# The transposed scores of the first attention as four products of 32 keys

### Which function is being tuned?

```python
attn = jnp.einsum('bhnd,bhmd->bhnm', q, k) * scale
attn = jax.nn.softmax(attn, axis=-1)
out = jnp.einsum('bhnm,bhmd->bhnd', attn, v)
```

### Which lines change?

In `score`, the one product of 128 keys by 512 queries becomes four products, each of 32 of the keys with the same 512 queries. Each is written to 32 partitions of the same bank, in the column tile that begins there. The semaphore is raised by the last of the four. What is computed is the same; nothing else in the kernel is touched.

```diff
                 rows = slice(0, SROWS + 2 if h < 2 else P)
-                nc.tensor.matmul(bank[:, :], KS[u // UNITS % 2][rows, h, j * P:(j + 1) * P], QS[u % 4][rows, h, :],
-                                 start=True, stop=True).then_inc(st_ready, 1)
+                for k in range(0, P, DP):
+                    ins = nc.tensor.matmul(bank[k:k + DP, :], KS[u // UNITS % 2][rows, h, j * P + k:j * P + k + DP], QS[u % 4][rows, h, :],
+                                           start=True, stop=True, tile_position=(0, k), skip_group_check=True)
+                ins.then_inc(st_ready, 1)
```

### What does the profiler show before the change?

How to read it: one execution, slowest core, us unless ns; L and a number is a source line. 1 busy time by engine, 2 the same in 40 slices (tenths; PEclk the granted TensorE clock), 3 DMA queues, 4 the chain that set the end, 5 groups by cost and what they waited for, 6 DMA issues and landing times. The chain is left out here.

```text
span 3444.9 us, 53972 instructions
## 1 busy us (share of the span) xinstructions
PE 3123.0 (91%) x19282; PEld 1274.0 (37%) x19282; DVE 2605.6 (76%) x5080; ACT 2311.7 (67%) x4177; POOL 226.8 (7%) x661
## 2 busy tenths in 40 slices
PE   9669999999999999997995599989888998898988
PEld 6412222222222222223773244444444444444343
DVE  7678888888888888882774686868677777767445
ACT  3237777777777777776552367676767777676755
POOL 0220000000000000001664000000000000000000
PEclk9869999999999999999998699999999999999999
DMA  5520101010101010000235888888888888887321
GB/s 186 166 77 10 41 10 41 10 41 10 41 10 41 10 41 10 10 1 1 80 105 167 280 272 276 269 278 274 269 275 266 283 269 276 269 279 256 119 75 37
DMA packets 340298, 467.99 MB, mean 136 GB/s; under 512 B 28256, under 2 KB 314944, under 8 KB 337472
## 3 DMA queue, kind: packets, MB, share of 16 engines
q1 hardware_dynamic: 339456, 462.97, 41.3%
q10 hardware_dynamic: 576, 1.57, 0.2%
HBM read 249.18 MB, written 214.70 MB: 135 GB/s over the span
## 5 line engine op out<-in xcount | busy, mean ns | idle before, releaser
L571 DVE TENSOR_REDUCE b_MX<-b_pS 128x2 f32<-128x1024 f32 x1024 | 1207.3, 1220 | 178.7 <-PE b_pS L462 174.3
L554 ACT ACTIVATE b_PT<-b_pST 128x512 f32<-128x512 f32 x2048 | 1058.7, 602 | 284.7 <-PE b_pST L490 284.7
L490 PE MATMUL b_pST<-b_QS,b_KS 98*128 98x512 bf16 (+1 forms) x2048 | 623.2, 386 | 6.9 <-ACT b_PT L554 6.8
L502 PE MATMUL b_pO<-b_PT,b_V 128*32 128x512 f32 x4096 | 546.6, 606 | 0.1
L1000 DVE TENSOR_REDUCE f_MX<-f_pS 128x1 f32<-128x512 f32 (+3 forms) x896 | 472.3, 582 | 97.0 <-PE f_pS L870 95.0
L963 ACT ACTIVATE f_PT<-f_pST 128x768 f32<-128x768 f32 (+3 forms) x480 | 340.1, 718 | 303.1 <-PE f_pST L908 300.2
L966 ACT ACTIVATE f_PT<-f_pST 128x1024 f32<-128x1024 f32 (+2 forms) x448 | 371.0, 865 | 82.6 <-PE f_pST L896 81.2
L490 PEld LDWEIGHTS b_pST<-b_QS,b_KS 98*128 98x128 bf16 (+1 forms) x2048 | 157.3, 97 | 639.2 <-ACT b_PT L554 517.9
L462 PE MATMUL b_pS<-b_KS,b_QS 64*128 64x512 bf16 x2048 | 336.4, 395 | 43.7 <-DVE b_MX L571 20.6
L1006 DVE CUSTOM_DVE_ANT_0 f_BD<-f_pS,f_BD 128x384 f32<-128x384 f32 (+2 forms) x512 | 256.1, 529 | 144.6 <-PE f_pS L876 122.8
L870 PE MATMUL f_pS<-f_KS,f_QS 96*128 96x512 bf16 (+3 forms) x896 | 278.4, 353 | 55.7 <-DVE f_RB L996 28.5
(11 more groups left out here) (184 smaller groups left out, 2722.5 us busy)
## 6 DMA issues: line engine op xcount, KB each, us to landing
f_BD<-RS SPq DMA_DIRECT2D x128, 768.0 KB, 5.3
PS<-f_BD SPq DMA_DIRECT2D x112, 768.0 KB, 5.8
RS<-f_RB SPq DMA_DIRECT2D x128, 512.0 KB, 6.2
f_REL<-PS SPq DMA_DIRECT2D x128, 512.0 KB, 8.6
QKS<-a_PARTS SPq DMA_DIRECT2D x32, 384.0 KB, 4.4
b_QS<-QKS SPq DMA_DIRECT2D x384, 32.0 KB, 2.1
QKS<-m_PARTS SPq DMA_DIRECT2D x32, 384.0 KB, 4.4
f_QS<-QKS SPq DMA_DIRECT2D x192, 64.0 KB, 5.5
```

The lines of the kernel that those rows point to most:

```text
L490: nc.tensor.matmul(bank[:, :], KS[u // UNITS % 2][rows, h, j * P:(j + 1) * P], QS[u % 4][rows, h, :], start=True, stop=True).then_inc(st_r ...
L502: ins = nc.tensor.matmul(pO[DP * h:DP * (h + 1), :], V[pair % 2][:, j, DP * h:DP * (h + 1)], PT[s % PTS][:, h, :], start=(j == 0), stop=(j ...
L554: nc.scalar.activation(PT[s % PTS][:, h, :], pST[n % ST_BANKS][:, :], ACT.Exp).then_inc(st_taken, 1)
L571: nc.vector.tensor_reduce(part, pS[n % S_TILES][:, :, :], AX_X, ALU.max).then_inc(item_taken, 1)
```

### What were the times without the change?

| what | before |
|---|---|
| median of three runs | 3450.85 us (3445.11 to 3455.65) |
| the profiled execution | 3446.7 us, span 3444.9 us |
| PE (TensorE matmul) busy | 3123.0 us, 91% |
| DVE (VectorE) busy | 2605.6 us, 76% |
| ACT (ScalarE) busy | 2311.7 us, 67% |
| from 600 to 1000 us, in the first attention: PE, DVE, ACT busy | 399.11, 356.55, 317.76 us of 400 |
| TensorE's granted clock in that stretch | 1.00 |

### Faster or slower?

The kernel now needs 1.6% less time.

The changed kernel took 3395.95 us in the median of four runs (3393.51 to 3398.88), the kernel before 3452.34 us beside it: a ratio of 0.984, 95% interval 0.9825 to 0.9849, some 56 us faster. The profiled execution after has a span of 3397.1 us; in the first attention TensorE's granted clock is 1.00 as before.

The account below looks back on a forecast made before the run. TensorE was taken to set the pace in the first attention: 0.23 us saved a round, about half lost waiting for VectorE, so 512 rounds by 0.1 us is 51 us, giving 3400 us, range 3345 to 3470.

Parts of the forecast that it names:

- Which term falls away: TensorE's round, first attention: two of four passages, 0.115 us each, fall away between scores and values, saving 0.23 us.
- That the quarters run at once: Scores, first attention: a score's four quarter products run at once like the four value products, giving a 2.40 us TensorE round.
- The strongest case against: bf16 quarters overlap less well, a score takes 0.1 us more: about 3540 us; chance of slower 0.23.
- The stagger that the sum allowed for: Between the quarters of a score: a little stagger makes TensorE's round 2.44 us instead of 2.40.
- That half is lost to VectorE: First attention: TensorE, 0.2 us earlier, waits for VectorE's reductions; about half the gain is kept, 0.1 us a round.
- 512 by 0.1 us: First attention: 512 rounds each keep 0.1 us, 51 us in all, giving 3400 us.
- a direction for the loss and a bound: VectorE does not follow TensorE that far; its reductions alone leave at most some 0.3 us a step.

### Why was the prediction right?

The main cause: TensorE lost about 0.12 us each time it went from scores to values or back, a passage; with the scores in the values' column tiles both of these passages are gone from seven steps in eight and one from the others, and waiting for VectorE takes back about half of what that saves. The 512 steps of the first attention, from the first exponential to the last, shrank from 1387.7 to 1335.6 us, by 52 us. The medians of the whole kernel differ by 56 us, the two traced executions, whose spans are 3444.9 and 3397.1 us, by 47.8.

- *Which term falls away.* The forecast took 0.115 us for each of four passages in a round (scores, items, score of head 3, values), and two of them as saved. Right: score 3 to values went from 0.33 to 0.22 us from start to start, values to the next scores from 0.99 to 0.86; the items, with a row tiling of their own, show no saving (0.54 us unhindered, 0.55 before).
- *That it needs the same column tiles, not the split.* With every score split in two of 64 keys, so that the tiles were not those of the values, both passages came back and the kernel took 3466 us, 14 more than before. With only the score of head 3 split in four of 32, the one passage that then joins products of like tiles was saved (0.22 us), the other was not (0.97), and the kernel took 3424 us: half the gain for a quarter of the split. So the saving sits at the border between scores and values. The change of type at that border, from bf16 to f32, stands in the changed kernel as before and so is not what a passage costs.
- *What a passage is.* The prediction did not say. The trace shows what goes with it: before, the weights of the values and of the scores behind them were loaded only as their products began; after, 0.21 and 0.43 us ahead, under the product still running. The Trainium skill, "TensorE: Matmul & The Clock Gate", Part 3, The mechanism, says that a weight load overlaps running products only where the row groups differ, and, a few lines before, also where it goes to the background weight buffer. The trace contradicts the first, since the values use 128 rows, the scores 98 or 128, all starting at row 0, and the loads overlap; it fits the second, though no row shows where a load goes. In the stretches read of these traces the loads at that border ran ahead where the neighbours had the same column tiles, and only there. Whether the late load is the cost itself, or goes along with something else that TensorE does when the tiles change, was not separated.
- *That the quarters run at once.* The strongest case against was that four bf16 quarters, with four times the loads, would overlap less well and cost 0.1 us a score. They cost nothing that can be seen: twelve quarters take 0.76 us, like three whole products. The stagger that the sum allowed for, 0.04 us a round, did not come either; a round in which TensorE waits for no one takes 2.38 us, where 2.40 to 2.44 was forecast.
- *That half is lost to VectorE.* Forecast: a TensorE 0.2 us faster waits for the reduction of the second item, a wait in one round postpones the next, so 0.1 us a round stays. Measured: a step fell from 2.686 to 2.582 us, with rounds of 2.38 and 2.63 us mostly in turn. With the reductions halved in both versions, the work of TensorE and ScalarE the same in count and shape, the steps of the changed kernel took 61 us less and those of the kernel before 8 us less: the passages were worth 105.5 us, 0.206 a step, and 52 of that was kept. The wait for VectorE is therefore where the other half went, not ScalarE or the number of small products. Why it is half can be read from VectorE's idle time: before, some 0.26 us in most rounds; after, 0.27 us in every second one, with four reductions in a row between.

So 512 by 0.1 us gave 3400 us, and 3395.95 was measured. The mechanism was right, but that the figure came so near is in part luck. The prediction gave a direction for the loss and a bound, not a sum that yields half. It also took all 512 steps as alike, and they are not: the rounds with a turn of maxima or outputs, one in eight, gained next to nothing (3.03 us before, 3.02 after), while the others gained 0.116 instead of 0.1 (2.639 to 2.523 us in the mean). The two misses cancel.

### What carries over to other kernels?

Where TensorE alternates between products, compare starts: if one product behind another of its kind costs less than one behind a different kind, the difference is the passage. Here it went when the neighbours were written in the same column tiles, even though that made four instructions of one. Then ask at once who follows: an engine with two buffers that ends just in time can take back part of what the faster one gains, here half, and a control in which its work is halved in both versions tells how much.

### What did the runs show that was not expected?

- Four times as many products and weight loads for the scores (8192 of each instead of 2048) took no more of TensorE's time, while two of 64 keys each cost 0.02 us more per three scores than either whole ones or four of 32.
- The faster round seldom settled near an even 2.5 us: rounds of 2.38 us, in which TensorE waits for no one, and of 2.63 us, as long as before, mostly alternate. A look at a single round would have shown either all of the gain or none.
- The rounds with a turn, one in eight, hardly got faster. In them the turn stands between score 3 and the values, so that only one border between scores and values is left; with halved reductions they gained 0.1 us (3.02 to 2.93), about one passage. In the full kernel VectorE takes it back: in two such rounds, from 1000.82 and 1018.70 us, the items take 0.66 and 0.63 us instead of 0.54, their second weight load waiting 0.25 and 0.22 us for a reduction.
